# Mask of the picked cross-attention scores on ScalarE instead of GpSimd, in a two-layer decoder kernel

### What is the reference?

```python
scores = jnp.einsum('bhsd,bhnd->bhsn', Q, K) / SCALE        # 2 x 16 heads x 512 x 77
topk_scores, topk_indices = jax.lax.top_k(scores, 32)
sparse_weights = jax.nn.softmax(topk_scores, axis=-1)
sel_V = jnp.take_along_axis(V[:, :, None, :, :], topk_indices[..., None], axis=3)
context = jnp.einsum('bhsk,bhskd->bhsd', sparse_weights, sel_V)
```

### Which lines change?

`gone` moves from GpSimd's list to ScalarE's. It becomes relu(-x * 2^-126 - 0.5), in place; with GONE set to -1.5 * 2^126 a removed score gives 1.5 - 0.5 = 1, and any other score gives 0. In the loop over `U` it stands ahead of `exps(U + 2)`, and in the later part ahead of the second `scores` of its step. `pick` stays on GpSimd and waits for the same semaphore.

```diff
-GONE = -3.0e38
+GONE = -1.5 * 2.0 ** 126
...
-            def gone(n):
-                q = n % 2
-                pool.wait_ge(gone_ready, n + 1)
-                pool.tensor_scalar(wk[q][:, :, :, :], wk[q][:, :, :, :], NEG, None, ALU.is_le)\
-                    .then_inc(gone_mask_ready, 1)
-
             def pick(n):
...
-                if r == 0 and n >= 1:
-                    gone(n - 1)
                 if U + 1 < NU:
                     divide(U + 1)
                 if r == 0 and n >= 1:
...
             def cross(step):
                 n, r = piece_late(step)
                 if r == 0:
-                    gone(n - 1)
                     pick(n - 1)
...
+            def gone(n):
+                q = n % 2
+                act.wait_ge(gone_ready, n + 1)
+                act.activation(wk[q][:, :, :, :], wk[q][:, :, :, :], ACT.Relu, bias=minus_half[:, 0:1], scale=-(2.0 ** -126))\
+                   .then_inc(gone_mask_ready, 1)
+
             def weights_x(n):
...
                 if r == 2 and n >= 1:
                     weights_T(n - 1, 1, 7)
+                if r == 0 and n >= 1:
+                    gone(n - 1)
                 if U + 2 < NU:
                     exps(U + 2)
                 evac_pt(U)
...
             def cross_two(at):
                 n, r = piece_late(at)
+                if r == 0:
+                    gone(n - 1)
                 if r == 0 and n + 1 < 16:
                     scores(n + 1, 1, 4)
```

### What does the profiler show before the change?

How to read it: one execution, slowest core, us unless ns; L and a number is a source line. 1 busy time by engine, 2 the same in 40 slices (tenths; PEclk the granted TensorE clock), 3 DMA queues, 4 the chain that set the end, 5 groups by cost and what they waited for, 6 DMA issues and landing times.

```text
span 587.6 us, 12150 instructions
## 1 busy us (share of the span) xinstructions
PE 520.9 (89%) x3954; PEld 413.7 (70%) x3954; DVE 384.4 (65%) x2192; ACT 309.2 (53%) x776; POOL 224.3 (38%) x235
## 2 busy tenths in 40 slices
PE   4888789988898999988999889978999899999997
PEld 2565348846666666767677567667777678999997
DVE  3567865433422598774598899877948979644643
ACT  2343225427875677675875667555775555322222
POOL 5015930013434364662554656552821443430000
PEclk9999999998999999999989999989899999999999
DMA  4600206504000000000000000003510000010000
GB/s 121 204 1 15 63 13 183 171 10 153 1 1 1 1 2 2 1 2 1 2 2 2 2 1 2 1 2 108 176 36 11 15 20 20 19 28 2 28 1 10
DMA packets 24088, 21.03 MB, mean 36 GB/s; under 512 B 2175, under 2 KB 18643, under 8 KB 24027
## 3 DMA queue, kind: packets, MB, share of 16 engines
q1 hardware_dynamic: 23515, 19.21, 10.8%
q0 software_dynamic: 512, 1.05, 0.6%
HBM read 17.22 MB, written 3.03 MB: 34 GB/s over the span
## 4 chain that ended last, share of the span: by engine, by line
PE 65%; DVE 17%; ACT 12%; issue 4%; POOL 1%; DMA 1%; DVEq 0%; ACTq 0%
PE ps L1835 53%; PE ps L2228 4%; DVE nmax L1131 2%; ACT w_mem L1569 2%; ACT prT L1582 2%; PE ps L2290 2%; DVE wk L1186 2%; PE ps L2423 2%; DVE sel_mem L1013 2%; DVE top L1176 2%; ACT f_mem L1534 1%; DVE bn L844 1%; DVE xn L857 1%; PE ps L2482 1%; ACT pr L1569 1%
## 5 line engine op out<-in xcount | busy, mean ns | idle before, releaser
L1131 DVE TENSOR_REDUCE nmax<-ps 128x2 f32<-128x256 f32 (+1 forms) x64 | 51.2, 821 | 66.9 <-PE ps L1835 64.6
L1186 DVE MATCH_REPLACE8 wk<-top,wk 128x77 f32<-128x77 f32 x384 | 80.5, 223 | 0.0
L704 POOL TENSOR_TENSOR w_mem<-w_mem,rinv 128x256 f32<-128x256 f32 (+3 forms) x44 | 53.0, 1216 | 50.8 <-DVE rinv L1137 50.3
L1302 DVE TENSOR_TENSOR sel_mem<-gr,ps 128x512 f32<-128x512 f32 x47 | 32.2, 685 | 50.0 <-ACT gr L1771 49.5
L1771 ACT ACTIVATE gr<-ps 128x512 f32<-128x512 f32 x47 | 28.0, 596 | 60.1 <-PE ps L1835 59.9
L1176 DVE MAX8 top<-wk 128x8 f32<-128x77 f32 x384 | 57.9, 223 | 0.2
L1835 PE MATMUL ps<-cat_mem 64*128 64x256 f32 (+7 forms) x276 | 54.9, 470 | 1.5 <-ACT cat_mem L1553 1.5
L1569 ACT ACTIVATE w_mem<-ps,nmax 128x128 f32<-128x128 f32 (+3 forms) x88 | 44.4, 519 | 12.2 <-DVE nmax L1131 12.2
L735 POOL TENSOR_SCALAR wk<-wk 128x616 f32<-128x616 f32 x16 | 28.0, 1752 | 53.7 <-DVEq L1190 53.4
L1835 PE MATMUL ps<-prT,cat_mem 128*64 128x128 f32 x640 | 43.7, 285 | 1.4 <-DVE x L1211 0.9
L1582 ACT ACTIVATE prT<-ps 128x768 f32<-128x768 f32 (+1 forms) x48 | 42.6, 887 | 0.1
(11 more groups left out here) (352 smaller groups left out, 1338.4 us busy)
## 6 DMA issues: line engine op xcount, KB each, us to landing
w_mem<-in_L_ffn_W_dram SPq DMA_DIRECT2D x12, 256.0 KB, 3.2
f_mem<-in_L_ffn_Wg_dram SPq DMA_DIRECT2D x8, 256.0 KB, 2.8
f_mem<-in_L_ffn_Wu_dram SPq DMA_DIRECT2D x8, 256.0 KB, 3.2
f_mem<-in_L_ffn_Wd_dram SPq DMA_DIRECT2D x8, 256.0 KB, 3.9
sel_mem<-slot_dram SPq DMA_DIRECT2D x7, 256.0 KB
sel_mem<-in_L_ffn_W_dram SPq DMA_DIRECT2D x4, 256.0 KB, 3.9
xs_dram<-zero SPq DMA_DIRECT2D x1, 960.0 KB, 6.0
ys_dram<-f_mem SPq DMA_DIRECT2D x15, 64.0 KB, 1.5
```

The costliest lines, as they stand in the source:

```text
L704: pool.tensor_tensor(pr[s][:, :, at:at + n], pr[s][:, :, at:at + n], rinv[:, i % 8, :].unsqueeze(2).to_broadcast([P, 2, n]), ALU.mult)\
L1131: dve.tensor_reduce(nmax[:, i % 8, :], ps[:, 2 * s:2 * s + 2, at:at + (c + 1) * P], X, ALU.max, negate=True).then_inc(nmax_ready, 1)
L1186: dve.match_replace(wk[q][:, t, h, :], top[q][:, t, h, 8 * r:8 * r + 8], src[:, t, h, :], GONE).then_inc(top_step, 1)
L1302: dve.tensor_tensor(hg[s][:, :], gr[s][:, :], ps[:, 2 * s + 1, :], ALU.mult)\
```

### How fast was the old version?

| quantity | value |
|---|---|
| median of three runs | 602.57 us (597.96 to 604.44) |
| the profiled execution | 589.41 us, span 587.6 us |
| TensorE matmuls busy | 520.9 us (89%) |
| VectorE busy | 384.4 us (65%) |
| ScalarE busy | 309.2 us (53%) |
| GpSimd busy | 224.3 us (38%) |
| GpSimd comparison for the mask, L735 | 16 x 1.752 us = 28.0 us |
| share of the chain that ended last | TensorE 65%, VectorE 17%, ScalarE 12%, GpSimd 1% |

### What did the forecast say?

The prediction took TensorE to bound the kernel through the cross-attention steps. It added 1.5 us for ScalarE's masks and subtracted 1 us for GpSimd's divisions, +0.5 us on 602.6 us, giving 603 us, range 596 to 609 us.

### Did it help?

Run time went up by 0.73%.

The changed kernel took 601.68 us (median of 20 runs, 595.53 to 611.21); the kernel before, run beside it, took 595.76 us (20 runs, 590.8 to 604.44). The ratio of the times is 1.0073, with a 95% interval of 1.0038 to 1.0107: slower by 0.7%, some 4.3 us. The three runs of before that were known ahead all lie above that median of 20. The profiled execution took 595.53 us, against 589.41 before.

What follows compares the result with a forecast made beforehand.

Steps and rivals of the forecast that it cites:

- GpSimd's earlier divisions would give 1 us back: Cross-attention steps: with the comparison gone, GpSimd's divisions might come earlier, returning 1 us of TensorE's 4.2 us waits on them.
- a quarter of ScalarE's bound: Nine masks in the attention stretch push back ScalarE's exponentials and eviction by at most 6.4 us; about 1.5 us reaches TensorE.
- the seven masks in the feed-forward part would cost nothing: Feed-forward part: ScalarE mostly waits for TensorE there, so the other seven masks add 0 us.
- The strongest way to a loss: ScalarE's in-order queue delays the eviction in all nine pieces, GpSimd returns nothing: +6.4 us, 609 us; slower by over 1%: 0.18.

### Why was the prediction right in its bounds and wrong in its sum?

The forecast was 603 us, no change, in a range of 596 to 609 us. The measured 601.68 us lies in the range, and slower by 0.7% lies within 1%. But the change is a loss of 0.7%, some 4.3 us and clear of the measurement, where +0.5 us was summed up. That the absolute number was so near is luck: the three times of before known then had a median of 602.57 us, and over 20 runs it was 595.76.

**Main cause.** At equal granted TensorE clock, in a fit over the runs of all kernels tried, the change costs 5.1 us (4.4 to 5.7), and the loss has two shares. One is new collisions between VectorE and GpSimd. With the comparison gone from GpSimd's queue, its division of a self-attention step started just ahead of VectorE's pair of two-input multiplications, `pick` followed without a gap, and the pair took 3.33 instead of 0.49 us. At the start of the feed-forward part `pick`, held back until its mask came through ScalarE's queue, ran against VectorE's three additions, which took 1.76 instead of 0.57 us. TensorE's work behind them came 1.47 and 1.20 us later. The other share is ScalarE's time: masks ahead of evictions that TensorE waits for, some 2.0 us by the traces. With a wait and one earlier mask that kept both collisions apart, all masks still on ScalarE, 1.9 of the 5.1 us went, where the traces have 2.7, and 3.2 us (2.4 to 3.9) stayed. With the masks left on GpSimd and sixteen extra activations of the same shape on ScalarE there was no collision, and the kernel lost 4.2 us (3.5 to 4.9). Neither share alone gives the loss. In the traces the changed kernel also starts 0.8 us later, because TensorE's clock rose later in the first 15 us of that execution; that this belongs to the change is not shown.

**That GpSimd's earlier divisions would give 1 us back: this step failed.** TensorE's waits on the divisions came to 3.6 us on weight loads and 2.2 us on matmuls, against 2.7 and 1.5 before. An earlier division was the harm: in one step it started 0.20 us ahead of VectorE's pair of multiplications instead of just behind their start. The prediction asked what an idle engine could be relieved of, and not what its freed time would run against; its sum has no term for the collisions, which brought 1.47 and 1.20 us.

**That a quarter of ScalarE's bound would come through in the self-attention steps, 1.5 us: the mechanism was right, and the size near.** ScalarE's gap of 2.38 us did take one mask, and where ScalarE was behind, the eviction came late and TensorE waited 0.70 us more. The mask took 0.80 us and not the 0.71 us of the exponential of the same shape. In the traces three of the nine masks made TensorE wait longer, by 0.55, 0.71 and 0.70 us, and 0.73 us of that was taken up by waits further on, which leaves 1.2 us. The quarter was set on seeing TensorE's weight loads wait seven times, 4.3 us in all, and not worked out from them, so that its size came near is in part luck.

**That the seven masks in the feed-forward part would cost nothing: this failed as well.** Two of them held up evictions and made TensorE 0.51 us late near 426 us and 0.36 us late near 461 us. Another waited in ScalarE's queue behind the first feed-forward step's work until 408.53 us, so that `pick` came 15.76 us after GpSimd was ready for it, and struck VectorE's additions. Taking that mask ahead of the step put the additions back from 1.76 to 0.57 us.

**The strongest way to a loss** was given as 6.4 us through ScalarE's queue in all nine self-attention pieces, with nothing back from GpSimd. The divisions gave nothing back, but only three of the nine came through; the rest of the loss came from the collisions, which the prediction had not named, and from the feed-forward part, which it had put at nothing.

The Trainium skill's page "ScalarE: Activation LUTs", section "What ACT_TABLE_LOAD costs", says that a bias from a pointer operand makes an activation about 93 ns longer than an immediate one. The mask, with its bias from a tile, took 0.80 us, and the exponential of the same shape, without one, 0.71 us, which agrees.

### What carries over to other kernels?

Before work is taken off an engine that is idle half the time, look at what follows it in that engine's queue and when: the freed time moves the next instructions forward, and what VectorE does at that moment with two SBUF inputs is the thing to read in the timeline. A single wait on GpSimd that kept the two apart took 2.84 us off VectorE here, and TensorE kept the pace of the kernel before through that stretch, since GpSimd had slack. An activation was free here only in a step where its engine waited, which an engine's idle half of the span does not show, and moving it behind one eviction only held up the next: with both collisions kept apart, the masks behind the evictions cost 2.6 us at equal granted clock, and ahead of them 3.2.

### What did the runs show that was not expected?

- The stall on VectorE is far longer than its work: a 128x128 two-input multiplication took 1.84 us instead of 0.29, and a 128x8 addition 1.36 instead of 0.17 us, each ending with GpSimd's instruction. Both kernels have one more such stall, where the context of the first quarter is normalised: the pair takes 3.07 us there in every trace but that of the kernel with the mask behind the eviction, where it takes 2.06.
- In the kernel before, the pair began 0.35 us before the end of GpSimd's one-input comparison (376.78 against 375.38 + 1.75) and was not stretched. By the rule of the Trainium skill's page "SBUF — State Buffer", section "Who interferes with whom", GpSimd's comparison, which reads SBUF, would hold the pair. The overlap is short, and GpSimd's spans are rough, so this does not show that a one-input operation of GpSimd never holds VectorE.
- Between the two traces of the kernel before, blocks of 60 matmuls behind the start repeat within 0.06 us where the granted clock is full, most of them within 0.02, while whole runs of one kernel differ by over 2%. A difference of half a per cent was read from the blocks and from the times at equal granted clock; the ratios alone, with intervals of about half a per cent to either side, could not tell the changed kernels from one another.
